# K and Q features of the last batch as one maximum on VectorE, and places of work in half scan units

## The chip, the cores and the metric

The kernel runs on one core of a Trainium2 chip. The metric is the device time of one execution in microseconds (us). The time before is 770.85 us, the median of 3 runs (770.3 to 774.05).

## What is computed

Two residual layers over 4 batches of 1024 tokens with 256 channels, in fp32. Layer 0 normalises x, runs a selective state scan with 16 states per channel, and a gated feed-forward net with ternary weights of width 1024 beside it. Layer 1 normalises again, runs linear attention with 16 heads of 16 (a feature map elu + 1 on Q and K), and a gated net with ternary weights of width 704. Cut to what matters:

```python
def _L1_attn_ref(x, wq, bq, wk, bk, wv, bv, wo, bo):
    Q = _heads(x @ wq.T + bq, B, S)
    K = _heads(x @ wk.T + bk, B, S)
    V = _heads(x @ wv.T + bv, B, S)
    Q = jax.nn.elu(Q) + 1.0
    K = jax.nn.elu(K) + 1.0
    KV = jnp.einsum('bhsd,bhse->bhde', K, V)
    QKV = jnp.einsum('bhsd,bhde->bhse', Q, KV)
    K_sum = jnp.sum(K, axis=-2)
    QK_sum = jnp.einsum('bhsd,bhd->bhs', Q, K_sum)
    out = QKV / (QK_sum[..., None] + 1e-08)
    out = out.transpose(0, 2, 1, 3).reshape(B, S, D_MODEL)
    return out @ wo.T + bo
xn = _layernorm(x, axis=-1)
x = x + _L0_attn_ref(xn, ...) + _L0_ffn_ref(xn, ...)
xn = _layernorm(x, axis=-1)
x = x + _L1_attn_ref(xn, ...) + _L1_ffn_ref(xn, ...)
```

With k for K before the feature map, elu(k) + 1 = max(k, 0) + exp(min(k, 0)), and also max(k + 1, exp(min(k, 0))).

## The kernel before

**Tiling.** A batch has two halves j of 512 tokens and two groups c of 128 channels. The states are spread over partitions: a scan unit is one instruction of 128 partitions (32 channels by 4 states) over 512 tokens. 2 halves x 2 groups x 4 state blocks x 4 channel blocks make UNITS = 64 units per batch and 256 in all. For unit n, ScalarE makes the decay exp(a dt) in a PSUM bank (decay, line 625, RING = 3 banks xr), POOL the input b x dt x u (into_state, L972, 4 buffers), VectorE scans in place (scan, L1163), copies the last column (L1179, first half only) and multiplies with C (product, L1180); TensorE sums the states of four units into y (reduce, L1470). ScalarE's decay of unit n waits for the product of unit n-3. dt and dt x u are spread over the partitions by DMA on SP's queue (time_steps, L562).

**Order of the work.** Each of the five engines runs one list of instructions in order and waits on semaphores. The list is written by a loop over SLOTS = 364 places. In each place an engine issues its scan step and then the other steps whose place is due, in the order in which they stand in the loop. The places are tables at the head of the file (A_ for ScalarE, G_ for POOL, V_ for VectorE, P_ for TensorE), one list for the first batch, one for both middle ones and one for the last; a place counts units from the start of the step's own batch, and `due` (L260) finds the steps of a place. Places of the last batch from 64 on lie behind the last scan unit; there the tables set only the order within an engine. This part is called the tail.

**Other steps.** Layer 0's net: wide matmuls into the PSUM tile pa (wide, L1388, called by up0, gated0, up1 and gated1: four fp16 matmuls each), Tanh on ScalarE (tanh0, L634; tanh1, L659), gate0 (L1186) and times_gate0 (L1193) on VectorE, gate1 (L1200) for layer 1, a high and a low fp16 part on ScalarE and POOL (high0 L650, low0 L985, high1 L663, low1 L991), and down0 (L1489 and L1485) into pz. add_y (L1209) and add_down (L1215) add y and pz to x. Then layer 1: to_tokens (L1502), tokens1 (L753), squares (L677), rstd on POOL (L919 to L927), normalise1 (L667), to_channels1 (L1511), parts1_of (L766, L767), low_part1 (L953). Attention: kv_proj (L1522 to L1525), k_parts on ScalarE, kv_sum (L1543) into pz, head_blocks (L1224 to L1231), q_proj (L1552), q_feature on ScalarE, q_sum on POOL (L998), denominators (L1564), attend (L1575), reciprocals (L1238), divide (L1248), back (L1585), attended (L806), outputs1 (L1598, L1602), add_out (L1258) and the store.

**Feature maps.** k_parts(m, t) for batch m and token tile t writes two terms, max(k, 0) and exp(min(k, 0)), to k_all (Relu of -k at L777, Relu of k at L778, copy of V at L779, Exp at L782), and kv_sum multiplies both terms with V, four fp32 matmuls per tile. q_feature(m, n) writes Relu(-q) to q_min (L797), Relu(q) to qf (L799) and Exp in place (L802); POOL adds the two. The PSUM banks px and, in the tail, also the three of xr, go round among the users in the order of their places (X_USERS, x_free); pz likewise (z_free). ScalarE's last read of a K or Q bank (kv_read, q_read) frees it.

```python
            for n in range(SLOTS):
                scan(n)
                for s in range(S0):
                    for b in due(n, V_GATE0, s):
                        gate0(b, s)
                product(n - 1)
```

In the texts below, a step is named by its function with batch and number in brackets, as down0(3, 2).

## Time and profile before

| | |
|---|---|
| median of 3 runs | 770.85 us |
| the profiled execution | 773.34 us |
| its span, first to last instruction | 771.7 us |
| busy: TensorE, VectorE, ScalarE, POOL | 677.9, 643.0, 546.3, 564.8 us |
| mean granted TensorE clock, share of full | 0.949 |
| first and last scan start | 33.4 us, 691.0 us |

The profile is of one execution. The busy time of an engine is the sum of its instructions; matmul ends are modelled, and in the records one instruction can begin before the last has ended, so starts tell the pace better than durations. A fp32 matmul appears as two records. The idle time before an instruction stands in brackets with the instruction that released it.

### The profile page before, as it was taken

What the parts mean: (1) busy time and instruction counts of PE and PEld (TensorE: products, weight loads), DVE (VectorE), ACT (ScalarE), POOL (GpSimd) and SP (SyncE); (2) the same over time, 40 slices, a digit from 0 to 9 for tenths busy, and PEclk for the clock granted to TensorE, in tenths of its full rate; (3) what the DMA queues carried; (4) which work ended last, traced back from release to release, by engine and by line L of the source; (5) the groups of instructions that cost most, each with busy time, mean ns of one, the idle gap of its engine ahead of it and who ended that gap; (6) DMA issues with size and microseconds to landing.
All of it is one profiled execution on the core that took longest, in us unless ns stands there. A gap on an engine that the chain in (4) does not pass through costs nothing.

```text
span 771.7 us, 10992 instructions
## 1 busy us (share of the span) xinstructions
PE 677.9 (88%) x3066; PEld 296.1 (38%) x3066; DVE 643.0 (83%) x962; ACT 546.3 (71%) x1129; POOL 564.8 (73%) x523
## 2 busy tenths in 40 slices
PE   4447659688979999999989999999899999998998
PEld 2112113234434444435434553334335543343563
DVE  3998999999997988899999998989999999972131
ACT  4764665688997855779998874987997647665530
POOL 2476788996978885796989886878888875942230
PEclk9957569889999999999999999999999999999999
DMA  9733345245333260436241524336042615000001
GB/s 324 221 116 69 95 109 115 58 110 123 96 63 91 72 149 20 111 99 152 75 105 64 136 69 96 87 97 163 16 112 64 170 27 124 15 14 1 1 2 54
DMA packets 40770, 71.04 MB, mean 92 GB/s; under 512 B 3907, under 2 KB 10374, under 8 KB 40710
## 3 DMA queue, kind: packets, MB, share of 16 engines
q1 hardware_dynamic: 38406, 66.15, 34.0%
q10 hardware_dynamic: 2304, 4.20, 1.4%
q8 instruction: 25, 0.41, 0.2%
q14 instruction: 35, 0.29, 0.1%
HBM read 32.06 MB, written 4.72 MB: 48 GB/s over the span
## 4 chain that ended last, share of the span: by engine, by line
PE 42%; POOL 15%; issue 13%; ACT 13%; DVE 11%; DMA 3%; SPq 2%; DVEq 0%; ACTq 0%; POOLq 0%
PE pa L1388 11%; POOL b_ring L972 7%; DVE xr L1163 6%; PE y L1470 3%; PE px L1602 3%; PE pz L1489 3%; ACT junk L677 2%; PE px L1598 2%; PE px L1525 2%; ACT xr L625 2%; PE pz L1485 2%; DMA dtb<-dtu 2%; DVE prod L1180 2%; PE px L1522 2%; PE pz L1543 2%
## 5 line engine op out<-in xcount | busy, mean ns | idle before, releaser
L972 POOL TENSOR_TENSOR b_ring<-dtb,bc 128x512 f32<-128x512 f32 x256 | 324.1, 1281 | 47.3 <-DVE xr L1163 30.7
L625 ACT ACTIVATE xr<-dtb,small 128x512 f32<-128x512 f32 x256 | 175.7, 689 | 58.9 <-DVE prod L1180 52.9
L1163 DVE TENSOR_TENSOR_SCAN xr<-xr,carry,b_ring 128x512 f32<-128x512 f32 x128 | 163.9, 1281 | 12.3 <-ACT xr L625 12.2
L1180 DVE TENSOR_TENSOR prod<-xr,bc 128x512 f32<-128x512 f32 x256 | 173.1, 677 | 0.2 <-PE y L1470 0.2
L1163 DVE TENSOR_TENSOR_SCAN xr<-xr,b_ring 128x512 f32<-128x512 f32 x128 | 156.6, 1223 | 11.5 <-ACT xr L625 6.5
L1388 PE MATMUL pa<-wide,q_w 128*128 128x512 f16 (+1 forms) x384 | 95.6, 380 | 8.4 <-DVE th L1186 2.8
L991 POOL TENSOR_TENSOR hid_raw<-th,hid_raw 128x512 f16<-128x512 f32 (+1 forms) x48 | 55.4, 1158 | 48.8 <-ACT hid_raw L663 48.8
L1470 PE MATMUL y<-prod,small 128*32 128x512 f32 x512 | 75.5, 664 | 6.4 <-DVE prod L1180 6.0
L985 POOL TENSOR_TENSOR hid<-th,hid 128x512 f16<-128x512 f32 x48 | 55.6, 1161 | 26.4 <-ACT hid L650 26.4
L1388 PE MATMUL pa<-xh,q_up 128*128 128x512 f16 x128 | 51.6, 403 | 24.2 <-DVE th L1186 22.5
L1200 DVE SCALAR_TENSOR_TENSOR th<-th,pa 128x512 f32<-128x512 f32 (+1 forms) x48 | 32.6, 679 | 39.4 <-PE pa L1388 19.8
L1388 PEld LDWEIGHTS pa<-wide,q_w 128*128 128x128 f16 (+1 forms) x384 | 34.9, 100 | 69.9 <-issue 32.9
L634 ACT ACTIVATE th<-pa,scale_sb 128x512 f32<-128x512 f32 x64 | 43.5, 680 | 25.2 <-PE pa L1388 25.0
L1388 PE MATMUL pa<-xh,q_gate 128*128 128x512 f16 x128 | 53.4, 417 | 5.6 <-ACT hid L645 3.3
L659 ACT ACTIVATE th<-pa 128x512 f32<-128x512 f32 (+1 forms) x48 | 28.3, 590 | 41.1 <-PE pa L1388 33.5
L1388 PE MATMUL pa<-xl,q_gate 128*128 128x512 f16 x128 | 53.3, 416 | 0.0
L1388 PE MATMUL pa<-xl,q_up 128*128 128x512 f16 x128 | 51.1, 399 | 0.0
L1186 DVE SCALAR_TENSOR_TENSOR th<-th,pa 128x512 f32<-128x512 f32 x64 | 43.2, 676 | 5.3 <-ACT th L634 5.3
L1489 PE MATMUL pz<-hid,q_down 128*128 128x512 f16 x192 | 44.1, 379 | 0.9 <-DVE xc L1215 0.9
L1193 DVE TENSOR_TENSOR th<-th,pa 128x512 f32<-128x512 f32 x48 | 32.6, 678 | 6.8 <-PE pa L1388 6.5
L1602 PE MATMUL px<-hid_raw,q_w 128*128 128x512 f16 x156 | 37.1, 379 | 0.0
L1543 PEld LDWEIGHTS pz<-vx,k_all 128*128 128x128 f32 x256 | 32.4, 191 | 9.2 <-issue 6.1
(197 smaller groups left out, 1209.5 us busy)
## 6 DMA issues: line engine op xcount, KB each, us to landing
bc<-bc_scratch SPq DMA_DIRECT2D x64, 256.0 KB, 3.2
dtb<-dt_sb SPq DMA_DIRECT2D x64, 256.0 KB, 4.2
dtb<-dtu SPq DMA_DIRECT2D x64, 256.0 KB, 4.9
xtok<-in_x_tok SPq DMA_DIRECT2D x8, 512.0 KB, 5.7
xc<-in_x_cm SPq DMA_DIRECT2D x8, 512.0 KB, 6.5
out_cm<-xc ACTq DMA_DIRECT2D x16, 256.0 KB, 2.0
wide<-in_w SPq DMA_DIRECT2D x2, 704.0 KB, 11.8
hid_raw<-in_w_up SPq DMA_DIRECT2D x1, 1024.0 KB, 8.1
```

The costliest lines, as they stand in the source:

```text
L625: nc.scalar.activation(xr[:, n % RING, :], dtb[:, 0, slot, :], ACT.Exp, scale=a_neg[:, k:k + 1]).then_inc(a_done, 1)
L634: nc.scalar.activation(th0[:, s % 2, :], pa[:, 0, :], ACT.Tanh, scale=scale_sb[:, 0, 0:1])\
L972: nc.gpsimd.tensor_tensor(out=b_ring[:, n % BRING, :], in0=dtb[:, 1, slot, :], in1=bc[:, 0, nb, :], op=ALU.mult).then_inc(b_done, 1)
L985: nc.gpsimd.tensor_tensor(out=hid0[:, slot0(s), 1, :], in0=th0[:, s % 2, :], in1=hid0[:, slot0(s), 0, :], op=ALU.subtract).then_inc(lo0_do ...
L991: nc.gpsimd.tensor_tensor(out=hid1[0:rows, s, 1, :], in0=th1[0:rows, s % 2, :], in1=hid1[0:rows, s, 0, :], op=ALU.subtract).then_inc(lo1_d ...
L1163: nc.vector.tensor_tensor_scan(out=bank, data0=bank, data1=b_ring[:, n % BRING, :], initial=carry[:, v:v + 1] if j else 0.0, op0=ALU.mult, ...
L1180: nc.vector.tensor_tensor(out=prod[:, n % PROD, :], in0=xr[:, n % RING, :], in1=bc[:, 1, nb, :], op=ALU.mult).then_inc(prod_done, 1)
L1388: last = mm(bank[0:rows, :], w[:, k, f * P:f * P + rows], part[k], start=(n == 0), stop=(n == 2 * KC - 1))
L1470: last = mm(y[q * CB:(q + 1) * CB, :], reduce_w, prod[:, (4 * g + q) % PROD, :], start=False, stop=(g % 4 == 3), tile_position=(0, q * CB))
L1489: last = mm(pz[:, :], q_down[:, i, cut], hid0[:, slot0(s), w, :], start=(i == 0 and w == 0), stop=False)
L1543: last = mm(kv_cols[c], k_all[:, term, t % 2, c * P:(c + 1) * P], vx[:, t % 2, c, :], start=False, stop=(t % (NT // 2) == NT // 2 - 1 and ...
L1602: last = mm(bank[:, :], q_w3[0:rows, f, c * P:(c + 1) * P], hid1[0:rows, j * FT1 + f, w, :], start=False, stop=(f == FT1 - 1 and w == 1))
```

## The change

The K and Q features of the last batch (Q: all four parts; K: token tiles 4 to 7) are made as one maximum by VectorE out of PSUM, max(k + 1, exp(min(k, 0))). ScalarE no longer writes the Relu of k and q there, kv_sum does one term for those tiles in place of two, POOL's q_sum is gone for that batch, and the bank is freed by VectorE's step. A function k_sum for POOL is added, and no tile is given to it. All places are counted in half units (BATCH_SLOTS = 128 per batch, SLOTS = 728): ScalarE's and POOL's scan steps and VectorE's scan are issued in even places, VectorE's product(n-1) at the start of the odd place behind scan(n), and every table of places is new. The reduce is issued every eighth place.

```diff
+def k_by(m, t):
+    return "DVE" if m == NBATCH - 1 and t >= NT // 2 else "PE"
+def q_by(m, n):
+    return "DVE" if m == NBATCH - 1 else "POOL"
...
+BATCH_SLOTS = 2 * UNITS
+SLOTS = 728
...
-V_TIMES0 = of((4, 10, 13, 14, 25, 29, 31, 34, 38, 45, 57, 62),
-    (1, 10, 14, 17, 27, 30, 35, 45, 46, 49, 58, 61),
+V_TIMES0 = of((8, 23, 28, 32, 50, 57, 62, 69, 81, 89, 115, 124),
+    (3, 21, 29, 35, 55, 60, 69, 90, 94, 101, 115, 123),
...
-V_OUT = of((101, 108, 112, 118),
-    (105, 108, 112, 118),
-    (132, 140, 143, 146))
+V_OUT = of((202, 217, 226, 238),
+    (211, 217, 225, 238),
+    (278, 281, 285, 290))
...
-G_LOW0 = of((4, 10, 14, 15, 27, 28, 30, 37, 43, 53, 61, 62),
-    (5, 12, 16, 23, 29, 30, 42, 45, 50, 55, 61, 61),
+G_LOW0 = of((7, 22, 33, 36, 54, 58, 62, 72, 87, 103, 119, 125),
+    (6, 22, 33, 49, 59, 62, 86, 93, 97, 106, 122, 125),
...
-G_PART1 = of((47, 49, 76, 76),
+G_PART1 = of((92, 101, 156, 158),
...
-V_DOWN = of((34, 38, 66, 69),
-    (35, 38, 66, 69),
-    (36, 38, 64, 68))
+V_DOWN = of((67, 76, 133, 138),
+    (70, 77, 133, 139),
+    (70, 88, 126, 138))
+V_K = of((108, 109, 116, 125, 149, 157, 167, 174),
+    (102, 108, 121, 126, 149, 158, 178, 180),
+    (118, 119, 119, 121, 151, 165, 171, 175))
+V_Q = of((140, 145, 203, 205),
+    (125, 145, 187, 220),
+    (134, 163, 190, 202))
...
@@ scalar: k_parts, q_feature, the loop
-                nc.scalar.activation(k_all[:, 0, t % 2, :], bank[:, 0:H], ACT.Relu)
+                if k_by(m, t) != "DVE":
+                    nc.scalar.activation(k_all[:, 0, t % 2, :], bank[:, 0:H], ACT.Relu)
...
-                nc.scalar.activation(qf[:, c, halves(j, c)], bank[:, :], ACT.Relu,
-                                     bias=cols[:, 2, c:c + 1]).then_inc(q_read, 1)
+                if q_by(m, n) != "DVE":
+                    nc.scalar.activation(qf[:, c, halves(j, c)], bank[:, :], ACT.Relu, bias=cols[:, 2, c:c + 1])\
+                        .then_inc(q_read, 1)
...
-                decay(n + LEAD)
+                if n % 2 == 0:
+                    decay(n // 2 + LEAD)
...
@@ vector
+                nc.vector.tensor_scalar(cols[:, 5, :], cols[:, 2, :], 1.0, None, ALU.add)
...
+            def k_max(m, t):
+                if k_by(m, t) != "DVE":
+                    return
+                dve.wait_ge(ke_done, 8 * m + t + 1)
+                nc.vector.scalar_tensor_tensor(out=k_all[:, 0, t % 2, :], in0=x_bank("kv", m, t)[:, 0:H], scalar=1.0,
+                                               in1=k_all[:, 1, t % 2, :], op0=ALU.add, op1=ALU.max).then_inc(kd_done, 1)
+            def q_max(m, n):
+                if q_by(m, n) != "DVE":
+                    return
+                c, j = n % 2, n // 2
+                dve.wait_ge(qe_done, 4 * m + n + 1)
+                dve.wait_ge(setup_dve, 1)
+                nc.vector.scalar_tensor_tensor(out=qf[:, c, halves(j, c)], in0=x_bank("q", m, n)[:, :],
+                                               scalar=cols[:, 5, c:c + 1], in1=q_min[:, :],
+                                               op0=ALU.add, op1=ALU.max).then_inc(qf_done, 1)
...
             for n in range(SLOTS):
-                scan(n)
+                if n % 2 == 0:
+                    scan(n // 2)
+                else:
+                    product(n // 2 - 1)
                 for s in range(S0):
                     for b in due(n, V_GATE0, s):
                         gate0(b, s)
-                product(n - 1)
...
@@ tensor: x_free, kv_sum, the loop
                     elif what == "kv":
-                        pe.wait_ge(kv_read, 8 * m + k + 1)
+                        if k_by(m, k) == "DVE":
+                            pe.wait_ge(kd_done, k_count("DVE", m, k))
+                        else:
+                            pe.wait_ge(kv_read, 8 * m + k + 1)
...
+                by = k_by(m, t)
+                if by == "DVE":
+                    pe.wait_ge(kd_done, k_count(by, m, t))
...
+                terms = 2 if by == "PE" else 1
                 for c in range(KC):
-                    for term in range(2):
+                    for term in range(terms):
...
-                if n % 4 == P_REDUCE % 4 and 0 <= n - P_REDUCE - 4 < NBATCH * UNITS:
-                    reduce((n - P_REDUCE - 4) // 4)
+                if n % 8 == P_REDUCE % 8 and 0 <= n - P_REDUCE - 8 < NBATCH * BATCH_SLOTS:
+                    reduce((n - P_REDUCE - 8) // 8)
```

The order of TensorE's steps at the end, that the new tables give (numbers of the last batch; reduce by its own number):

```
before: ... reduce 62, q_proj 0, gated1 1, up1 2, down0 2, gated1 2, reduce 63, down0 3, up1 3, to_tokens 2, to_tokens 3, gated1 3, up1 4, gated1 4, up1 5, gated1 5, to_channels1 2, to_channels1 3, q_proj 1, kv_proj 4, up1 6, gated1 6, q_proj 2, kv_proj 5, kv_proj 6, kv_sum 4, up1 7, kv_proj 7, kv_sum 5, kv_sum 6, gated1 7, up1 8, kv_sum 7, q_proj 3, ...
after:  ... reduce 62, q_proj 0, gated1 1, kv_sum 3, up1 2, gated1 2, down0 2, down0 3, reduce 63, to_tokens 2, up1 3, to_tokens 3, gated1 3, up1 4, gated1 4, up1 5, gated1 5, to_channels1 2, to_channels1 3, q_proj 1, kv_proj 4, up1 6, kv_proj 5, up1 7, kv_sum 4, kv_sum 5, gated1 6, kv_proj 6, gated1 7, up1 8, kv_proj 7, q_proj 2, kv_sum 6, kv_sum 7, q_proj 3, ...
```

## Rows read from the trace of the kernel before

**Rows 1.** Windows by stage: us, busy (x) of PE, PEld, DVE, ACT, POOL; PEclk; DMA; GB/s.

```profile
33.00:192.00 159.00, 109.45 (x410) 35.94 (x411) 148.09 (x209) 104.15 (x209) 128.72 (x118) 0.76 0.41 101
192.00:371.00 179.00, 169.94 (x791) 75.08 (x789) 160.21 (x240) 142.44 (x305) 144.36 (x132) 0.99 0.40 99
371.00:532.00 161.00, 156.29 (x754) 70.84 (x754) 148.77 (x221) 132.72 (x283) 132.93 (x124) 1.00 0.38 95
532.00:693.00 161.00, 153.66 (x741) 68.92 (x740) 149.16 (x226) 116.39 (x233) 126.91 (x112) 1.00 0.28 70
693.00:772.00 79.00, 71.93 (x334) 37.40 (x332) 17.96 (x34) 31.00 (x73) 20.94 (x21) 1.00 0.04 14
```

**Rows 2.** Who waited for whom, VectorE, 33 to 693 us: total, times, longest.

```profile
DVE xr L1163 <- ACT xr L625: 18.8, 23, 3.1
...
DVE xr L1163 <- POOL b_ring L972: 3.6, 5, 1.3
```

**Rows 3.** Timeline of VectorE: scans that waited for POOL (start us, us, ..., [idle before]).

```profile
234.18 1.23 DVE L1163 TENSOR_TENSOR_SCAN xr<-xr,b_ring 128x512 f32<-128x512 f32 x1 [0.99 <-POOL b_ring L972]
...
366.04 1.23 DVE L1163 TENSOR_TENSOR_SCAN xr<-xr,b_ring 128x512 f32<-128x512 f32 x1 [0.69 <-POOL b_ring L972]
...
531.00 1.23 DVE L1163 TENSOR_TENSOR_SCAN xr<-xr,b_ring 128x512 f32<-128x512 f32 x1 [1.28 <-POOL b_ring L972]
```

**Rows 4.** Timeline of VectorE: scans that waited for ScalarE.

```profile
290.18 1.29 DVE L1163 TENSOR_TENSOR_SCAN xr<-xr,carry,b_ring 128x512 f32<-128x512 f32 x1 [3.09 <-ACT xr L625]
...
555.60 1.23 DVE L1163 TENSOR_TENSOR_SCAN xr<-xr,b_ring 128x512 f32<-128x512 f32 x1 [1.03 <-ACT xr L625]
...
681.04 1.29 DVE L1163 TENSOR_TENSOR_SCAN xr<-xr,carry,b_ring 128x512 f32<-128x512 f32 x1 [1.08 <-ACT xr L625]
```

**Rows 5.** Timeline of VectorE: steps that waited for TensorE.

```profile
65.58 0.69 DVE L1193 TENSOR_TENSOR th<-th,pa 128x512 f32<-128x512 f32 x1 [1.44 <-PE pa L1388]
...
321.76 0.69 DVE L1193 TENSOR_TENSOR th<-th,pa 128x512 f32<-128x512 f32 x1 [1.64 <-PE pa L1388]
...
341.06 0.75 DVE L1258 SCALAR_TENSOR_TENSOR xc<-px,small,xc 128x512 f32<-128x512 f32 x1 [1.08 <-PE px L1602]
...
486.19 0.69 DVE L1193 TENSOR_TENSOR th<-th,pa 128x512 f32<-128x512 f32 x1 [1.48 <-PE pa L1388]
...
667.99 0.75 DVE L1258 SCALAR_TENSOR_TENSOR xc<-px,small,xc 128x512 f32<-128x512 f32 x1 [0.74 <-PE px L1602]
```

**Rows 6.** Groups by line, 700 to 772 us: xcount | busy us, mean ns | idle.

```profile
L1200 DVE SCALAR_TENSOR_TENSOR th<-th,pa 128x512 f32<-128x512 f32 x7 | 4.8, 686 | 25.1 <-ACT th L659 13.2 <-PE pa L1388 11.8
...
L998 POOL TENSOR_TENSOR wide<-wide,q_min 128x512 f32<-128x512 f32 x3 | 3.8, 1267 | 4.2 <-ACT q_min L802 4.2
...
L799 ACT ACTIVATE wide<-xr,small 128x512 f32<-128x512 f32 x2 | 1.4, 698 | 0.0
...
L778 ACT ACTIVATE k_all<-xr 128x256 f32<-128x256 f32 x3 | 1.1, 381 | 0.0
```

**Rows 7.** Timeline of TensorE: one kv_sum of the last batch, and what follows it.

```profile
724.84 1.05 PE L1543 MATMUL pz<-vx,k_all 128*128 128x129 f32 x8
725.73 1.03 PE L1388 MATMUL pa<-wide,q_w 128*128 128x512 f16 x4
```

**Rows 8.** Timeline of VectorE and TensorE in the tail.

```profile
695.53 0.75 DVE L1215 SCALAR_TENSOR_TENSOR xc<-pz,sdown,xc 128x512 f32<-128x512 f32 x1 [2.03 <-PE pz L1485]
...
708.46 1.89 PE L1388 MATMUL pa<-wide,q_w 128*64 128x512 f16 x8 [2.01 <-ACT th L659]
...
711.67 1.09 PE L1511 MATMUL xr<-small,hid_raw 128*128 128x128 f32 x8 [1.33 <-ACT hid_raw L667]
```

**Rows 9.** Timeline of TensorE: the low projection at both clocks, and the pace's return.

```profile
60.14 3.70 PE L1404 MATMUL pz<-xs,small 128*96 128x512 f32 x4 [3.26 <-ACT xh L714]
...
66.06 0.38 PE L1388 MATMUL pa<-xh,q_up 128*128 128x512 f16 x1
...
567.74 1.88 PE L1404 MATMUL pz<-xs,small 128*96 128x512 f32 x4
```

More of the change, by code:

```diff
@@ L42 @@
 RAW1 = FT1 * H
-SMALL = (P, CB, P, HPC, KC * NQ * NSB, KC * (RANK + 2 * NS), H, 5 * KC)
+SMALL = (P, CB, P, HPC, KC * NQ * NSB, KC * (RANK + 2 * NS), H, 6 * KC)
 SMALL_W = sum(SMALL)
@@ new lines @@
+A_NORM0 = of((-64, -64, 2, 3),
+    (-59, -56, 8, 9),
+    (-62, -57, 2, 5))
+A_PARTS0 = of((-54, -48, 4, 15),
+    (-52, -47, 11, 13),
+    (-51, -45, 10, 25))
+A_LOW = of((-40, 22),
+    (-42, 26),
+    (-32, 29))
+A_SP = of((-32, -22, 28, 30),
+    (-33, -24, 32, 34),
+    (-28, -22, 32, 38))
+A_LN = of((-14, 51),
+    (-16, 50),
+    (-15, 51))
+A_TOK = of((77, 82, 139, 140),
+    (87, 91, 138, 141),
+    (87, 91, 133, 133))
+A_NORM1 = of((89, 89, 146, 146),
+    (95, 95, 146, 146),
+    (94, 94, 139, 139))
@@ L253 @@
+P_SUM1 = of((1,),
     (0,),
     (0,))
-P_DOWN = of((30, 33, 66, 67),
-    (33, 35, 64, 66),
-    (33, 36, 63, 67))
+P_DOWN = of((63, 70, 131, 135),
+    (66, 70, 129, 134),
+    (66, 72, 128, 128))
 def due(n, places, i):
-    return [b for b in range(NBATCH) if UNITS * b + places[b][i] == n]
+    return [b for b in range(NBATCH) if BATCH_SLOTS * b + places[b][i] == n]
 def users(*steps):
-    order = sorted((UNITS * b + p, rank, n, name, b) for rank, (name, places) in enumerate(steps)
+    order = sorted((BATCH_SLOTS * b + p, rank, n, name, b) for rank, (name, places) in enumerate(steps)
@@ L992, in low1, with k_sum @@
                                         in1=hid1[0:rows, s, 0, :], op=ALU.subtract).then_inc(lo1_done, 1)
+            def k_sum(m, t):
+                if k_by(m, t) != "POOL":
+                    return
+                pool.wait_ge(ke_done, 8 * m + t + 1)
+                nc.gpsimd.tensor_tensor(out=k_all[:, 0, t % 2, :], in0=k_all[:, 0, t % 2, :], in1=k_all[:, 1, t % 2, :],
+                                        op=ALU.add).then_inc(kp_done, 1)
             def q_sum(m, n):
+                if q_by(m, n) != "POOL":
+                    return
                 c, j = n % 2, n // 2
@@ L1078, in _ @@
                         q_sum(m, p)
+                for t in range(NT):
+                    for m in due(n, G_K, t):
+                        k_sum(m, t)
         @block.vector
@@ L1300, in _ @@
                         add_down(b, k // 2, k % 2)
+                for t in range(NT):
+                    for m in due(n, V_K, t):
+                        k_max(m, t)
+                for p in range(4):
+                    for m in due(n, V_Q, p):
+                        q_max(m, p)
                 for m in due(n, V_BLOCKS, 0):
@@ L1722 @@
     small += [by_chunk(a[k]) for k in ("L0_attn_b_dt_out", "L0_attn_D", "L1_attn_bq", "L1_attn_bo")]
-    small.append(np.zeros((P, KC)))
+    small.append(np.zeros((P, 2 * KC)))
     arrays = {
```

355 lines of the change are left out of this document (173 added, 182 removed).

## The prediction

> **What bounds the kernel now.** I read the busy time of each engine by stage first [rows 1]. The reader is to see five stages: the first batch's 64 scan units (33 to 192 us), the same for the second, third and fourth batch, and a tail from 693 us, when the last scan is done. VectorE is busy 148.1 of 159 us in the first stage, then 160.2 of 179, 148.8 of 161 and 149.2 of 161. It idles 10.9, 18.8, 12.2 and 11.8 us, 53.7 us in all. TensorE idles 50 us in the first stage, at a mean clock of 0.76, but only 9.1, 4.7 and 7.3 us in the next three, 21.1 us together. So from 192 us on two engines are nearly full at once, and in the first stage VectorE alone sets the pace. The tail is TensorE's: 71.9 of 79 us, the last 3 us of which are the final store.
>
> Next the waits of VectorE before 693 us [rows 2]. The scan waits 18.8 us for ScalarE's decay into its bank (23 times) and 3.6 us for POOL's product. No wait is large, and none is the chain's; the time is in some thirty places of 0.6 to 3 us. What the change can win there is the sum of such places, place by place.
>
> **The places of work.** A place was a unit's number, now it is a half unit. I wrote out by hand, from the tables and the loops of issue, the order of each engine's steps before and after, and compared. PE keeps its order best: no step of it is more than one reduce (four units) away, and most pairs are only swapped with a neighbour. ScalarE has 78 steps one unit earlier and 50 one later, POOL is shuffled most. All the scan work is the same; only its order changes. On VectorE two things are new: product(n-1) stands in the odd half unit, ahead of what is placed there, and 52 steps that could not stand between scan(n) and product(n-1) now do, while 25 of the 64 gate0 left that spot.
>
> Where the waits of before were, the new order reads so. POOL: the scans at 234.18, 366.04 and 531.00 waited 0.99, 0.69 and 1.28 us behind a run of two to four POOL steps (in the first case low0(1,1), low1(0,4), and low_part1 (0,2) and (0,3), in brackets the batch and the number); each run is now split by a unit, the longest on POOL falls from four steps to three. 3.0 us go [rows 3]. ScalarE: at 290.18 a part of normalise0 of batch 2 moves behind decay 100 (two activations of 128x256, which I put at 1.0 of the 3.09 us); at 555.60 parts0(3,2) leaves the front of decay 203 (1.03 us); at 681.04 k_parts(3,2) leaves that of decay 252, though tanh0(3,15) takes its place (1.08 us). 3.1 us go [rows 4]. Steps that wait for TensorE: times_gate0 at 321.76 and 486.19 stands behind one more scan and its matmuls earlier (1.64 and 1.48 us), at 65.58 it also moves one product later (1.44 us), and three add_out, one in each of three batches, of which 341.06 and 667.99 are the first and the last, now have a scan in front of them (1.08 to 0.74, together some 2.7 us). 7.3 us go [rows 5]. The rest stays: the scan at 635 us still stands behind store2.0, the gates at 221, 243, 388 and 652 us keep their neighbours.
>
> That is 13.4 us of 53.7. I do not take all. TensorE has only 21.1 us of idle time against VectorE's 42.8 in the last three stages [rows 1], half as much, so a VectorE wait removed there is worth about a half: 6.7 us. And a reshuffled order makes waits that the trace of before cannot show. Its bounds: nothing new (the full 13.4 us gained), or as many new waits as old ones went and half as many again (6.7 us lost). I take 6.0 us of gain, near the halved sum, since the runs of steps on ScalarE and POOL in one unit became shorter (units with four or more on ScalarE from 17 to 10).
>
> **K and Q as a maximum, in the last batch.** q_feature loses its second Relu (0.698 us) four times, POOL's q_sum (1.27 us) goes four times, k_parts loses its Relu (0.38 us) for the four last tiles [rows 6]. VectorE gets four maxima of 128x512 out of PSUM (0.69 us, the gate1 row) and four of 128x256; for those the trace has no row, and the bounds are half and all of 0.69 us, I take 0.4. Where: all eight are issued in the tail, after scan 255, where VectorE is busy 18 of 79 us [rows 1]. So they cost the scan nothing, and 4.4 us of VectorE work are covered by TensorE's 72 us. If that cover were gone they would cost 4.4 us. The Trainium skill ("VectorE: DVE Perf Modes", the errata section) prices a VectorE step from PSUM at 120 cycles plus its columns at 0.96 GHz, an estimate of 0.39 us for 256 columns and 0.66 for 512; the row has 0.69, and with the page's figures the sum would be the same, as the work is covered.
>
> On the path is TensorE's share: kv_sum does one term in place of two for four tiles, 8 fp32 matmuls less. Four of them (eight records) take 0.89 us from 724.84 to 725.73 [rows 7], so 8 x 0.22 = 1.8 us go from an engine that is the bound there. The new waits: kv_sum and the reuse of the PSUM bank wait for VectorE, not ScalarE. Queued behind k_max(3,4) are gate1(3,5), q_max(3,1), k_max(3,5); I count 0.5 us of stall at kv_sum(3,5), as its K parts now come after q_feature(3,1) on ScalarE and it stands two steps earlier on PE. Two more columns of the small inputs (1 KB) and one VectorE step of 128x2 in setup cost nothing: VectorE waits there for rstd0 of the first tokens, which comes from POOL. If that cover were gone, it would be below the 0.38 us that 256 columns take on ScalarE.
>
> **The tail's new order.** Before, gated1(3,2) and reduce(63) stood between down0(3,2) and down0(3,3), and up1(3,3) in front of to_tokens(3,2). They hid add_down's 0.75 us. Now down0(3,3) follows down0(3,2) at once and waits for add_down(3,2), about 0.85 us. Then reduce(63), and to_tokens(3,2) waits for add_y and add_down(3,3), 0.69 + 0.75 us. The layer norm behind it (four accumulating copies, squares, rstd, four normalisations) had 2.0 and 1.3 us of TensorE idle time [rows 8]; it now starts later against the same cover (up1 and gated1 of 3, 4 and 5), and I count waits of 0.5, 2.1 and 0.8 us. New idle: 0.85 + 1.45 + 3.4 + 0.5 = 6.2, against 3.3 before, so +2.9 us. With the 1.8 us of matmuls less, the tail is 1.1 us longer; bounds -1.8 (all of it hidden) and +4.
>
> **Sum.** -6.0 + 1.1 = -4.9 us, on a span of 771.7, 766.8; with the 1.6 us around it the profiled execution would be 768.4 against 773.34. That execution stood 2.5 us above the median of 770.85, so the median becomes 766.0 us.
>
> **The rivals.** *Nothing measurable:* the order changes in both directions and new waits replace those listed; the tail's loss and the matmuls cancel. For it: PE's order hardly changes and PE is 94 to 97% full. Against: the first stage has PE idle and VectorE waits of 0.8 to 1.8 us. With 2 of the 6 us left it would give 770.85 + 1.1 - 2 = 770.
>
> *The tail's waits lower TensorE's clock (slower):* at 60.14, after 3.26 us of idle time, four fp32 matmul records of 512 columns took 3.70 us, the 1.2 GHz level; the same step at 567.74, with no wait, took 1.88 us, the 2.4 GHz level [rows 9]. Before, the gaps of 2.0 and 1.3 us in the tail left the granted clock at 1.00. In the new order the waits in front of up1(3,5) and to_channels1(3,2), 2.1 and 0.8 us, come after 0.85, 1.45 and 0.5 us within 15 us. It decides if they run together into a piece as long as the one at 60.14. There the full pace was back at 66.06, 6 us later, so the loss is 3 us each time; for two falls 6, plus the waits themselves coming out at their bound of +4, and no scan gain: 770.85 + 10 = 781, with one fall and half the scan's gain 770.85 + 3 + 4 - 3 = 775. The Trainium skill ("TensorE: Matmul & The Clock Gate", Part 1) says that the array's clock is halved when the engine has lately been idle and is given back after it was busy. By that rule this rival decides; the trace agrees at 60.14 us.
>
> *The maxima do not stay beside other work:* each is in the chain from K's projection to kv_sum, and head_blocks is behind them. It would add at most 4 x 0.4 us, 768, and is within the forecast's own range; I give it 0.1 of the forecast's 0.50.
>
> *It doesn't do what it says:* k_by gives VectorE the tiles 4 to 7 alone, and POOL's k_sum never runs; so the change of engine touches only the tail, 1.8 us of TensorE work. That is certain from the diff, and the forecast has it.
>
> **How the numbers follow.** About 0.5% (3.85 us) is what a measurement of this kernel can tell from no change. The forecast of a net gain in the places has 0.50, its own range 758 to 767. Nothing measurable has 0.28, 767 to 774.7. The tail with its clock has 0.12 and a scan that lost more than it won (half of the loss bound, 3.4 us, plus the tail's 1.1, 775.4) has 0.10. Faster 0.50, same 0.28, slower 0.22. The range leaves out a tenth on each side: 757.5, near the bound of the full 13.4 us, to 776.
>
> **What would show it.** Right: the three POOL and three ScalarE waits and the add_out waits gone, VectorE's idle time before the last scan at some 45 us in place of 53.7, the last scan near 685 us in place of 691; kv_sum of the last four tiles at 0.45 us; TensorE's idle time in the tail at 6 us with waits for VectorE at down0(3,3) and to_tokens(3,2). Wrong: VectorE's idle time unchanged under other names, or the last scan at 690 us or later; a tail as short as before less 1.8 us, if the waits that I counted don't come; or a granted clock below 1 after 690 us.

## The result: the changed kernel is 1.5% slower

The changed kernel takes 783.02 us (median of 4 runs, 781.44 to 784.74) beside 771.31 us for the kernel before (4 runs, 770.3 to 774.05): ratio 1.0151, 95% interval 1.0121 to 1.0181. It is 11.7 us slower. The forecast was 766.0 us with a range up to 776, so the result lies outside the range and on the other side of no change.

The profiled execution took 783.05 us, its span is 781.4 us. The busy time by stage, cut at about the same units of work as [rows 1] (columns as there):

```profile
33.00:191.00 158.00, 103.14 (x408) 35.23 (x409) 148.30 (x207) 104.34 (x210) 129.68 (x119) 0.85 0.41 104
191.00:371.00 180.00, 169.81 (x797) 74.75 (x799) 161.61 (x241) 141.87 (x301) 143.31 (x131) 1.00 0.40 96
371.00:537.00 166.00, 157.64 (x751) 70.62 (x752) 150.11 (x224) 132.68 (x284) 131.53 (x122) 0.99 0.37 92
537.00:701.00 164.00, 153.53 (x740) 68.55 (x739) 148.35 (x223) 116.38 (x234) 128.30 (x113) 1.00 0.28 70
701.00:781.40 80.40, 71.25 (x321) 35.65 (x319) 22.92 (x43) 28.71 (x67) 16.54 (x17) 1.00 0.04 14
```

The reader is to see that no engine has more work before the tail. In the four scan stages VectorE is busy 608.4 us beside 606.2, and idle 59.6 us in place of 53.7; the last scan starts at 698.74 us in place of 691.03. So 7.7 us of the 9.7 between the two spans were lost before the tail, and 2.0 in it. The starts of the same scan in both traces say where. The changed kernel is ahead by 1.0 us at scan 64, behind by 0.9 at scan 128, by 5.4 at scan 192 and by 7.7 at scan 255. TensorE's granted clock in the second to fourth stages is 1.00, 0.99 and 1.00, beside 0.99, 1.00 and 1.00 before, so the change spends no more time at the lower clock there than the kernel before.

Not all of the loss is waiting. From the first to the last scan start VectorE issues the same 888 instructions in both traces; its idle time rises from 53.7 to 58.6 us and its busy time from 604.0 to 607.1. The 3.1 us are small amounts in many steps (a gate0 occupies 0.612 us in place of 0.595); what causes them was not isolated.

The waits of VectorE before 701 us, in groups as in [rows 2]:

```profile
DVE xr L1207 <- ACT xr L652: 21.5, 29, 1.9
DVE th L1244 <- PE pa L1463: 8.3, 6, 1.9
...
DVE th L1244 <- ACT th L686: 2.2, 2, 1.9
DVE th L1237 <- PE pa L1463: 1.9, 5, 0.7
DVE xr L1207 <- POOL b_ring L1002: 1.5, 1, 1.5
```

L1207 is the scan, L652 the decay, L1230 gate0, L1237 times_gate0, L1244 gate1, L1463 the wide matmuls, L661 and L686 the Tanh of layer 0 and of layer 1, L1002 POOL's input of the scan. The scan's waits for POOL fell from 3.6 us in five places to 1.5 in one, and times_gate0's for TensorE from 6.5 to 1.9. The scan's waits for ScalarE rose from 18.8 us in 23 places to 21.5 in 29. Taken instruction by instruction (waits of 0.3 us or more, scans 0 to 255), 51 waits of 47.8 us became 55 of 51.0 us. Waits of 24.3 us stood in front of instructions that don't wait any more, and waits of 29.7 us stand in front of others that had not waited; the 21 that are in both fell from 23.5 to 21.4 us.

All eleven waits that the prediction called gone by their start times [rows 3 to 5] are gone, but for 0.38 us at one times_gate0. The twelfth, the add_out of the middle batch that it counts without a time, kept 0.54 of its 0.84 us. What the prediction didn't see is what stands beside them:

```profile
288.25 0.69 DVE L1244 SCALAR_TENSOR_TENSOR th<-th,pa 128x512 f32<-128x512 f32 x1 [1.94 <-ACT th L686]
288.86 1.28 DVE L1207 TENSOR_TENSOR_SCAN xr<-xr,carry,b_ring 128x512 f32<-128x512 f32 x1
...
539.26 1.23 DVE L1207 TENSOR_TENSOR_SCAN xr<-xr,b_ring 128x512 f32<-128x512 f32 x1 [1.53 <-POOL b_ring L1002]
...
564.36 1.23 DVE L1207 TENSOR_TENSOR_SCAN xr<-xr,b_ring 128x512 f32<-128x512 f32 x1 [0.96 <-ACT xr L652]
...
694.38 1.29 DVE L1207 TENSOR_TENSOR_SCAN xr<-xr,carry,b_ring 128x512 f32<-128x512 f32 x1 [1.35 <-ACT xr L652]
```

This is the timeline of VectorE in the changed kernel. Scan 100 (at 288.86) lost its wait of 3.09 us [rows 4], and the gate in front of it got one of 1.94 us for a Tanh on ScalarE. Scan 193 lost 1.28 us [rows 3], and scan 194 (at 539.26) waits 1.53 us for POOL. Scan 203 lost 1.03 us, and scan 204 (at 564.36) waits 0.96. Scan 252 lost 1.08 us, and scan 254 (at 694.38) waits 1.35. Four of the removed waits came back within two units.

The largest single loss is 3.7 us between scans 144 and 152. This chain stands there, ScalarE's timeline first, then TensorE's with one window of it, then VectorE's:

```profile
410.23 0.42 ACT L710 ACTIVATE xtok<-xtok 128x256 f32<-128x256 f32 x1 [2.19 <-DMA xtok<-in_x_tok]
...
411.04 0.67 ACT L757 ACTIVATE dt_sb<-pz,small 128x512 f32<-128x512 f32 x1
```
```profile
411.85 1.09 PE L1486 MATMUL pz<-lbc,small 64*128 64x512 f32 x2 [1.70 <-ACT dt_sb L757]
412.88 1.31 PE L1545 MATMUL y<-prod,small 128*32 128x512 f32 x8
414.12 0.61 PE L1463 MATMUL pa<-xh,q_gate 128*128 128x512 f16 x1
414.52 0.63 PE L1463 MATMUL pa<-xl,q_gate 128*128 128x512 f16 x1
...
414.00:416.00 2.00, 2.00 (x9) 0.97 (x6) 1.77 (x4) 1.72 (x6) 2.00 (x3) 0.50 0.02 4
```
```profile
412.32 1.23 DVE L1207 TENSOR_TENSOR_SCAN xr<-xr,b_ring 128x512 f32<-128x512 f32 x1 [1.14 <-ACT xr L652]
...
422.05 0.69 DVE L1230 SCALAR_TENSOR_TENSOR th<-th,pa 128x512 f32<-128x512 f32 x1 [1.77 <-ACT th L661]
```

sums0(3,0) (L710) stands ahead of the step inputs of batch 2 in ScalarE's new list, and its tokens had not landed. Behind its 2.19 us stand step_inputs(2,2), for which TensorE waits 1.70 us, and decay 147, for which the scan waits 1.14. Then the matmuls start 0.40 to 0.43 us apart, where they start 0.22 us apart at the full clock: the pace of 1.2 GHz (granted clock 0.50), up to about 417 us. How much of the 3.7 us this one step is, sum_back shows below.

In the tail TensorE's timeline shows the waits that the prediction counted:

```profile
705.89 2.75 PE L1564 MATMUL pz<-hid,q_down 128*128 128x512 f16 x12 [0.94 <-DVE xc L1259]
...
713.03 0.66 PE L1577 MATMUL px<-small,xc 128*128 128x128 f32 x4 [1.68 <-DVE xc L1259]
...
716.49 1.89 PE L1463 MATMUL pa<-wide,q_w 128*128 128x512 f16 x8 [0.64 <-ACT th L686]
719.93 1.89 PE L1463 MATMUL pa<-wide,q_w 128*64 128x512 f16 x8 [1.56 <-ACT th L686]
722.62 1.09 PE L1586 MATMUL xr<-small,hid_raw 128*128 128x128 f32 x8 [0.80 <-ACT hid_raw L694]
...
732.06 1.09 PE L1625 MATMUL pz<-vx,k_all 128*128 128x129 f32 x8
732.99 1.03 PE L1463 MATMUL pa<-wide,q_w 128*128 128x512 f16 x4
```

0.94, 1.68, 0.64, 1.56 and 0.80 us, 5.6 together, against 3.3 before [rows 8]. L1564 is down0(3,3), L1577 to_tokens(3,2), L1586 to_channels1(3,2). Two tiles of kv_sum take 0.93 us (732.06 to 732.99), where one took 0.89 [rows 7]. The first maximum of K, in VectorE's timeline:

```profile
728.97 0.42 DVE L1266 SCALAR_TENSOR_TENSOR k_all<-xr,k_all 128x256 f32<-128x256 f32 x1 [8.46 <-ACT k_all L810]
```

### The profile page after: what moved, and what is told of

It reads as the page before. It is cut to its first block, busy times and chain, and to the rows that moved or that the text cites. A ratio compares the mean times of both kernels' runs of the same rounds, so it can differ in the third digit from the quotient of the medians.

```text
span 781.4 us, 10961 instructions
## 1 busy us (share of the span) xinstructions
PE 672.4 (86%) x3050; PEld 292.8 (37%) x3050; DVE 650.5 (83%) x971; ACT 543.6 (70%) x1121; POOL 559.9 (72%) x519
## 4 chain that ended last, share of the span: by engine, by line
PE 46%; POOL 13%; issue 12%; ACT 10%; DVE 10%; DMA 4%; SPq 3%; ACTq 0%; DVEq 0%; POOLq 0%
PE pa L1463 12%; POOL b_ring L1002 7%; DVE xr L1207 5%; PE pz L1564 4%; PE y L1545 4%; PE px L1684 3%; PE pz L1560 3%; PE px L1600 3%; PE pz L1625 2%; PE px L1597 2%; DMA dtb<-dtu 2%; DVE prod L1224 2%; ACT xr L652 2%; PE px L1680 2%; POOL hid L1015 1%
## 5 line engine op out<-in xcount | busy, mean ns | idle before, releaser
L1002 POOL TENSOR_TENSOR b_ring<-dtb,bc 128x512 f32<-128x512 f32 x256 | 324.5, 1281 | 61.7 <-DMA dtb<-dtu 37.6
L652 ACT ACTIVATE xr<-dtb,small 128x512 f32<-128x512 f32 x256 | 175.9, 689 | 73.0 <-DVE prod L1224 58.4
L1207 DVE TENSOR_TENSOR_SCAN xr<-xr,carry,b_ring 128x512 f32<-128x512 f32 x128 | 164.1, 1282 | 13.2 <-ACT xr L652 10.5
L1207 DVE TENSOR_TENSOR_SCAN xr<-xr,b_ring 128x512 f32<-128x512 f32 x128 | 156.6, 1223 | 13.4 <-ACT xr L652 11.0
L1463 PE MATMUL pa<-wide,q_w 128*128 128x512 f16 (+1 forms) x384 | 95.5, 380 | 7.3 <-DVE th L1230 2.6
L1545 PE MATMUL y<-prod,small 128*32 128x512 f32 x512 | 72.0, 636 | 12.6 <-DVE prod L1224 11.0
L1463 PE MATMUL pa<-xh,q_up 128*128 128x512 f16 x128 | 51.8, 405 | 29.0 <-DVE th L1230 25.4
L1463 PE MATMUL pa<-xh,q_gate 128*128 128x512 f16 x128 | 53.1, 415 | 9.5 <-DVE th L1237 6.4
L1463 PEld LDWEIGHTS pa<-wide,q_w 128*128 128x128 f16 (+1 forms) x384 | 34.9, 100 | 65.9 <-issue 30.2
L661 ACT ACTIVATE th<-pa,scale_sb 128x512 f32<-128x512 f32 x64 | 43.6, 681 | 18.0 <-PE pa L1463 14.2
L1463 PE MATMUL pa<-xl,q_gate 128*128 128x512 f16 x128 | 52.6, 411 | 0.0
L1244 DVE SCALAR_TENSOR_TENSOR th<-th,pa 128x512 f32<-128x512 f32 (+1 forms) x48 | 32.6, 678 | 23.6 <-PE pa L1463 14.1
L1463 PE MATMUL pa<-xl,q_up 128*128 128x512 f16 x128 | 51.8, 405 | 0.0
L1230 DVE SCALAR_TENSOR_TENSOR th<-th,pa 128x512 f32<-128x512 f32 x64 | 43.2, 676 | 6.0 <-ACT th L661 5.9
L1564 PE MATMUL pz<-hid,q_down 128*128 128x512 f16 x192 | 44.1, 379 | 3.2 <-POOL hid L1015 2.3
L686 ACT ACTIVATE th<-pa 128x512 f32<-128x512 f32 (+1 forms) x48 | 28.1, 586 | 18.5 <-PE pa L1463 17.1
L690 ACT ACTIVATE hid_raw<-th 128x512 f16<-128x512 f32 (+1 forms) x48 | 29.8, 622 | 12.8 <-DVE th L1244 12.8
L1463 PEld LDWEIGHTS pa<-xh,q_up 128*128 128x128 f16 x128 | 13.0, 102 | 64.0 <-issue 54.5
```

Source lines behind the costliest of these rows:

```text
L652: nc.scalar.activation(xr[:, n % RING, :], dtb[:, 0, slot, :], ACT.Exp, scale=a_neg[:, k:k + 1]).then_inc(a_done, 1)
L661: nc.scalar.activation(th0[:, s % 2, :], pa[:, 0, :], ACT.Tanh, scale=scale_sb[:, 0, 0:1])\
L1002: nc.gpsimd.tensor_tensor(out=b_ring[:, n % BRING, :], in0=dtb[:, 1, slot, :], in1=bc[:, 0, nb, :], op=ALU.mult).then_inc(b_done, 1)
L1207: nc.vector.tensor_tensor_scan(out=bank, data0=bank, data1=b_ring[:, n % BRING, :], initial=carry[:, v:v + 1] if j else 0.0, op0=ALU.mult, ...
L1230: nc.vector.scalar_tensor_tensor(out=slot, in0=slot, scalar=1.0, in1=pa[:, 0, :], op0=ALU.add, op1=ALU.mult).then_inc(t1_done, 1)
L1463: last = mm(bank[0:rows, :], w[:, k, f * P:f * P + rows], part[k], start=(n == 0), stop=(n == 2 * KC - 1))
```

## The experiments

Kernels with old places have them doubled, in the changed kernel's half units. A step on VectorE that stood behind product(n-1) takes the odd place. All ratios are against the kernel before, run on the same chip in between.

**The two halves of the change: max_only and places_only.** In max_only the tables are the old ones, and the maxima stand in the tail.

```diff
-A_SUM0 = of((-96, -96, 0, 0),
-    (-93, -93, -7, -4),
-    (-96, -89, -22, -19))
+A_SUM0 = of((-96, -96, 0, 0),
+    (-94, -92, -8, -4),
+    (-92, -92, -24, -22))
...
```

> The old places, each written as twice its number (VectorE's steps other than gate0 at the odd half unit behind the product, so that every engine keeps its old order), with the new maxima for K and Q put into VectorE's tail. If the new places are what costs (the theory), this is as fast as before or faster: 771.3 less up to 1.8 us of TensorE work in the tail, 769 to 771. If the maxima, their waits or the half units as such cost (the rival), it is slower than before by 5 us or more, about 776 to 783.

771.31 us (10 runs), ratio 0.9999 (0.9975 to 1.0023): as fast as before, without the gain of up to 1.8 us that was hoped for.

places_only keeps the new tables and gives every K and Q feature back to TensorE's two terms and to POOL:

```diff
-    return "DVE" if m == NBATCH - 1 and t >= NT // 2 else "PE"
+    return "PE"
-    return "DVE" if m == NBATCH - 1 else "POOL"
+    return "POOL"
```

> The new places with the old features: ScalarE writes both terms, kv_sum does both, POOL adds Q. If the places cost, it stays as slow as the changed kernel or a little slower, 782 to 785 us. If the maxima cost, it goes back to 771 to 774 us.

786.73 us, ratio 1.0178 (1.0133 to 1.0223), above the expected 782 to 785. The places are the whole loss. The maxima and the half-unit loop (with product in the odd place) change nothing that can be measured with the old order. With the new order the profile gives the maxima 3.4 us: from the start of the last scan to the end of the span is 86.1 us in places_only and 82.7 in the changed kernel. The ratios of these two don't separate (1.0178 and 1.0151, the intervals overlap).

**One step back: sum_back.** sums0(3,0) behind the step inputs of batch 2.

```diff
-    (-96, -89, -22, -19))
+    (-92, -89, -22, -19))
```

> The changed kernel with one number back: ScalarE's first half of the token sums of batch 3 at place -92 (twice the old one) in place of -96. In the changed kernel it stood ahead of two step_inputs and two decays and waited 2.2 us for the load of xtok at 410 us, and the scan lost 3.7 us there against before. If that one step is the cause of this loss, the kernel takes 2 to 4 us less, 779 to 781 us, and the loss between scans 144 and 152 is gone. If the loss there has another cause, or is made up for elsewhere, 782 to 784 us.

782.66 us, ratio 1.0134 (1.0094 to 1.0175); beside the changed kernel's 1.0151 that can't be told from nothing. In the trace the loss between scans 144 and 152 fell from 3.7 to 1.7 us, and TensorE kept its pace there. It is not gone, so the step is not the whole cause. Two other kernels with the new order there and the step unchanged, places_only and tail_back, also kept the full clock in that stretch, and lost 2.7 and 2.6 us. So of the 3.7 us about 1.0 goes with the lower clock and about 1.0 with the step; 1.7 stay without a cause. But by scan 80, long before the edited step, this kernel had lost 1.6 us more than the changed one. TensorE's timeline of sum_back there, with a window of 1 us (granted clock third from the end):

```profile
225.30 0.58 PE L1463 MATMUL pa<-xh,q_up 128*128 128x512 f16 x1 [1.94 <-ACT th L686]
225.67 0.63 PE L1463 MATMUL pa<-xl,q_up 128*128 128x512 f16 x1
...
225.20:226.20 1.00, 0.90 (x3) 0.38 (x4) 1.00 (x3) 1.00 (x3) 1.00 (x1) 0.57 0.29 43
```

and of the changed kernel:

```profile
225.24 0.38 PE L1463 MATMUL pa<-xh,q_up 128*128 128x512 f16 x1 [1.93 <-ACT th L686]
225.45 0.38 PE L1463 MATMUL pa<-xl,q_up 128*128 128x512 f16 x1
...
225.20:226.20 1.00, 0.96 (x5) 0.33 (x5) 1.00 (x3) 1.00 (x3) 1.00 (x1) 1.00 0.34 49
```

The gap is the same, 1.94 and 1.93 us; behind it the granted clock is 0.57 and the matmuls start 0.4 us apart in the one, 1.00 and 0.2 us in the other. So the one-profile account of an edit carries an error of this size. Two traces of one order can differ by more: max_only has the scan order of the kernel before, and starts its last scan 2.7 us earlier; at scan 80 it is 2.9 us ahead already. Against max_only's trace the changed kernel lost 10.4 us before the tail, against that of the kernel before 7.7.

**The tail's order back: tail_back.** The old order around down0(3,2), down0(3,3) and to_tokens(3,2), with the scan's new order (TensorE's part of the edit; VectorE and ScalarE follow it):

```diff
-    (66, 72, 128, 128))                                         # P_DOWN
+    (66, 72, 128, 130))
-    (108, 125, 128, 147, 153, 154, 177, 183, 204, 208, 220, 245))   # P_G1
+    (108, 125, 129, 147, 153, 154, 177, 183, 204, 208, 220, 245))
-    (105, 121, 126, 135, 151, 153, 170, 172, 183, 207, 210, 236))   # P_U1
+    (105, 121, 126, 131, 151, 153, 170, 172, 183, 207, 210, 236))
-    (85, 90, 130, 140))                                         # P_TOK
+    (85, 90, 131, 132))
```

> The changed kernel with the old order of the steps around down0(3,2) and down0(3,3) on TensorE, VectorE and ScalarE: gated1(3,2) and reduce 63 between the two, up1(3,3) ahead of to_tokens(3,2). If the exposed add_down steps are what the tail lost, TensorE's idle time there falls from about 6 to 3 us and the kernel takes 2 to 3 us less, 780 to 781 us. If the layer norm behind it sets the end anyway, under 1 us less, 782 to 783 us.

782.22 us, ratio 1.0121 (1.0071 to 1.0171). By the ratio that is 2.3 us less than the changed kernel, but the intervals overlap. The tail from the last scan became 81.3 us in place of 82.7. The waits did shrink to one of 2.8 us, as the theory had it, but behind that one the clock fell. TensorE's timeline and a window:

```profile
718.93 3.49 PE L1463 MATMUL pa<-wide,q_w 128*64 128x512 f16 x8 [2.83 <-ACT th L686]
...
720.00:725.00 5.00, 5.00 (x18) 2.20 (x16) 0.00 (x0) 4.54 (x10) 2.53 (x3) 0.78 0.00 0
```

The same eight matmuls took 1.89 us in the changed kernel (at 719.93), so 1.6 us of the gain went to the lower clock. four_back, further on, has the same tail order and the same fall, behind the same 2.83 us.

**Cuts by place.** In seven kernels each step takes its new place if the mean of its old and new place, counted from the start of the kernel, lies on one side of a cut, and the old one on the other side. `of` takes four lists for that, one for each batch:

```diff
-def of(first, middle, last):
-    return first, middle, middle, last
+def of(*lists):
+    return lists
```

tail_new has the old order up to half unit 504 and the new one behind it, scan_new the opposite, and three_batches_new the new order up to 392:

> All lists in the old order up to place 504 (unit 252), the new order from there, on every engine, with the maxima. The changed kernel's tail was 2.0 us longer than that of before (82.7 against 80.7 us from the last scan's start) although 8 matmuls fewer run there. If the tail's loss is its own order's, this kernel has the scan of before and the tail of the change: 773 to 774 us. If the tail is only late because of what the scan left undone, 771 us.

> The other half: the new order up to place 504, the old order in the tail, with the maxima. If the places in the scan cost by themselves: last scan at 698 to 700 us as in the changed kernel, the tail 80 to 81 us, 779 to 781 us in all. If the loss in the scan needs the new order of the tail's steps, 772 to 775 us.

> The new order up to place 392 (unit 196, the end of the third batch's scan), the old order behind it. The trace of the changed kernel lost 1.9 us in the second batch's 64 units, 4.5 in the third's and 2.3 in the fourth's. If these are separate losses, each at its own places, the scan is late by 5.4 to 5.9 us at unit 192 and stays so: 776.5 to 778 us. If an earlier loss only uses up slack that would be lost later anyway, it ends at 779 us or more; if the old order makes it up again, at 773 us or less.

Later the cuts at 128 and 256 followed, each from both sides:

> The changed kernel's places for steps up to half unit 128 (the first batch), the old ones doubled behind it; maxima as in the changed kernel. If the loss adds up by place: the offset at scan 64 was 1.2 us against the kernel with the old places, so 772.5. If it is only fit: anywhere, with jumps behind unit 64 where the two orders meet.

> New places up to half unit 256 (two batches), old ones behind. Adding up: between 771.3 and the 777.7 of three batches; by the scan offsets at unit 128 (3.6 us against the old places) 774.9.

> The complement: old places up to half unit 256, new ones behind. Adding up: with two_batches_new it makes the changed kernel's loss of 11.7 us in all, so 783.0 - 3.6 = 779.4. Fit: the meeting of the two orders costs by itself, as it did in the kernel with only the last list new (795.5), and it lies above 783.

> Old places up to half unit 128, new ones behind. Adding up: 783.0 - 1.2 = 781.8. Fit: above 783.

| cut (half units) | new up to it | new behind it | sum of the two losses |
|---|---|---|---|
| 128 | 771.50 us, 0.9996 (0.9979 to 1.0013) | 783.43 us, 1.0144 (1.0114 to 1.0174) | 1.40% |
| 256 | 776.11 us, 1.0041 (1.0021 to 1.0061) | 780.70 us, 1.0122 (1.0093 to 1.0150) | 1.63% |
| 392 | 777.72 us, 1.0080 (1.0051 to 1.0108) | not run | |
| 504 | 782.11 us, 1.0119 (1.0063 to 1.0176) | 773.15 us, 1.0017 (0.9993 to 1.0042) | 1.36% |
| none | 783.02 us, 1.0151 (1.0121 to 1.0181) | | 1.51% |

At each cut the two sides add up to the whole within their intervals. So the loss belongs to stretches of the order and not to how they meet. Of the numbers expected by adding up, 773 to 774 (tail_new) and 776.5 to 778 (three_batches_new) held. The other five missed by 1.0 to 1.6 us, first_batch_new downwards and the rest upwards: 772.5 for 771.50, 774.9 for 776.11, 779.4 for 780.70, 779 to 781 for 782.11 and 781.8 for 783.43. This last lies above 783, where the rival, fit, had it; but the kernel before took 772.23 us beside it, and by the ratio it is 782.4.

The first batch's new order costs nothing. In the left column the next three stretches cost about 0.4% each (0.45, 0.39 and 0.39), some 3 us. The right column gives 0.22% for the second batch and 1.05% for the third and fourth together; a difference of two such ratios is known to 0.3 to 0.6%, so the sizes of single stretches are rough. The tail's order costs 0.17 to 0.32%, at the edge of what is measured: tail_new's own interval holds no loss. The traces are sharper. From the last scan to the end, all eight kept traces with the new tail order and the maxima take 82.7 us, to 0.04, and all five with the old one (max_only among them) 80.1. Against these 2.6 us, tail_new's scans from 240 on gain 0.9 us, which fits the four matmuls of up1(3,2) that moved from there into the tail.

**Several late steps back: step_back, three_back, four_back.**

```diff
-    (-10, 8, 52, 87))            # G_STEP, in step_back, three_back and four_back
+    (-14, 8, 52, 87))
-    (-96, -89, -22, -19))        # A_SUM0, in three_back and four_back
+    (-92, -89, -22, -19))
-    (15, 29, 39, 39, 63, 65, 71, 91, 101, 107, 121, 121))   # G_LOW0, as above
+    (15, 29, 39, 39, 59, 62, 71, 91, 101, 107, 121, 121))
```

> The changed kernel with one place back: POOL's time_step(3,0) at -14 (its old place doubled) in place of -10, so that the dt x u of the fourth batch starts to spread some two units earlier. Theory (single local waits, each of which costs what it shows): the loss of 1.6 us between scans 192 and 194 (1.53 us of POOL's wait for dtb, 1.58 us on ScalarE) goes, the last scan starts 1.6 us earlier and the time falls from 783.0 to 781.4. Rival (the offset belongs to the fit of the orders as a whole, so a wait removed is given back within a few units): no wait at scan 193, the last scan start unchanged within 0.5 us, 783.0.

783.02 us, ratio 1.0147 (1.0115 to 1.0180): nothing, as the rival had it. But the wait at scan 194 did not go either, so it did not test the two against each other; ScalarE's decay waited 1.98 us for dtb and the scan 1.53. SP's queue of step_back shows why (start and duration of the steps that issue the loads):

```profile
519.22 1.05 SPq L589 DMA_DIRECT2D dtb<-dtu  x1
525.38 1.17 SPq L574 DMA_DIRECT2D bc<-bc_scratch  x2
526.65 0.55 SPq L589 DMA_DIRECT2D dtb<-dt_sb  x1
```

dtu is ready earlier, and its first quarter goes out at 519.22 us in place of 522.34. The other three quarters stand in SP's queue behind states(3,0,2) (bc, at 525.38 us, and 525.75 in the changed kernel). The step that the theory took for the late one was not the one that ended the wait.

> The changed kernel with three late steps of the fourth batch back in their old places: sums0(3,0) behind the inputs of batch 2 (-96 to -92), time_step(3,0) (-10 to -14), POOL's low0(3,4) and low0(3,5) (63, 65 to 59, 62) ahead of down0(3,0), which waited 1.49 us for them. Theory of local waits: 2.0 us (as the run with sums0 alone showed at scans 144 to 152) + 1.6 + 1.6 = 5.2 us, 777.8. Rival, given back: the places where the waits were are free of them, and the last scan starts less than 2 us earlier, 781 to 783.

780.66 us, ratio 1.0117 (1.0093 to 1.0142). The last scan starts 2.6 us earlier than in the changed kernel (5.1 us behind the kernel before in place of 7.7). The wait at down0(3,0) is gone, the jump at scans 144 to 152 is 1.7 us in place of 3.7, the wait at scan 194 stays. By ratio 2.6 us came back of the 5.2 that the theory of local waits summed; without the 1.6 us of the step that proved not to be the cause the sum is 3.6. The intervals of this kernel and the changed one overlap, and 0.7 of the 2.6 us in the trace stood at scan 128 already, ahead of the edited steps.

> The same three steps back, and the old order around down0(3,2), down0(3,3) and to_tokens(3,2) at the start of the tail as well. Local waits: 5.2 us and the 1.5 us by which that order shortened the tail before (82.7 to 81.2 us), 776.3. Given back: 780 to 782. In either case above the kernel before, as batches 1 and 2 keep their new order.

778.90 us, ratio 1.0096 (1.0072 to 1.0120): with 11 edited places of the tail besides, 4.2 us of the 11.7 are back; its interval ends just below the changed kernel's. It lies between the two expectations (776.3, and 780 to 782), and is still slower than the kernel before, as expected.

**Parts of the order that don't belong together: pool_new and last_new.** pool_new has the old places for all engines but POOL, last_new the old lists of the first and middle batches with the new list of the last.

> All old places, with the maxima, but POOL's tables the new ones. POOL was reordered most, and in the changed kernel down0 waited for POOL's low0 (0.80 and 1.49 us), which it never did before, and POOL itself waited 32 us for the spread of dt x u (11 before). If POOL's order is a main cause, 3 us or more slower than the same kernel with old POOL places, 774 to 777 us. If POOL has slack, as its 72% of busy time says, 770 to 772 us.

803.83 us, ratio 1.0412 (1.0363 to 1.0461), where 774 to 777 was expected if it mattered. POOL's order alone, against the others' old one, costs 32 us. POOL is busy 70% of the span. The scan's waits in its trace:

```profile
DVE xr L1207 <- ACT xr L652: 29.1, 30, 4.2
...
DVE xr L1207 <- POOL b_ring L1002: 3.3, 2, 2.8
```

and ScalarE's in the same stretch:

```profile
ACT th L661 <- POOL hid L1015: 12.3, 8, 2.7
```

For POOL's own product the scan waits only 3.3 us, beside 3.2 in max_only. It waits 29.1 us for ScalarE's decay, beside 16.7. Tanh (L661) waits 12.3 us for POOL's low0, which frees its buffer, and the decays stand behind it in ScalarE's queue. That is the largest rise, but not all: VectorE's idle time between the first and the last scan is 78.4 us beside 51.7, so 12.4 of 26.7 us are the decay, 5.4 more are gate0's waits for Tanh. TensorE's clock fell besides:

```profile
540.00:725.00 185.00, 163.17 (x748) 72.69 (x746) 157.47 (x226) 119.40 (x238) 130.27 (x116) 0.94 0.26 64
```

The granted clock is 0.94 in the last scan stage, where it is 1.00 in max_only. How much of the 32 us that is, no run separates.

> The kernel with the maxima, and the new places for the last batch alone (the lists of the first and of the middle batches are the old ones doubled). The steps of the last list begin in batch 2, with the inputs and sums of batch 3. Local waits: up to scan 144 nothing, then 3.7 us (sums0(3,0) ahead of the inputs), 1.6 us at scan 193, 1.6 us at down0(3,0), and 2.6 us in the tail: 771.3 + 9.5 = 780.8, of which some is won back as in the changed kernel, where batch 3 lost 2.3 us in all: 771.3 + 3.7 + 2.3 + 2.6 = 779.9. Rival: what loses is the new order of all engines in the middle batches; then last_new lies near 774 to 776.

795.48 us, ratio 1.0304 (1.0276 to 1.0332), a miss of 15 us on the theory's own number, and of 20 on the rival's 774 to 776. Up to scan 152 nothing is lost: the 3.7 us of sums0(3,0) don't come here, though its place is the new one. From there on 21.6 us go, in steps like this one in VectorE's timeline:

```profile
484.86 1.29 DVE L1207 TENSOR_TENSOR_SCAN xr<-xr,carry,b_ring 128x512 f32<-128x512 f32 x1 [4.90 <-ACT xr L652]
```

Here too the clock takes part: it is 0.98 and 0.97 in the third and fourth stages, beside 1.00 in max_only.

A cut in time leaves each stretch with one order, except around the cut. A cut by list does not: from batch 2 on, steps of the last list (old or new) run among those of the middle list for the whole of a batch. That the mixed stretch is what costs is argued from the two kinds of cut; it was not isolated.

## Why the prediction was wrong

**The scan term is the step that failed.** It stood at -6.0 us and the new order costs some 9: by the cuts up to 504, 1.19% of 771.8, 9.2 us (4.9 to 13.6), by the traces 7.7 against the kernel before and 10.4 against max_only. The part that read which waits vanish held: all eleven went (0.38 us of one stayed), and with others 24.3 us of waits in all, more than the 13.4 listed. What failed is the price of the new ones. I bounded them by "as many new waits as old ones went and half as many again", an end from which I then stepped away for a reason that decides nothing: fewer units with four steps or more on ScalarE. The trace shows 29.7 us new for 24.3 gone, a fifth more than an even trade. The bound on the loss (6.7 us) was too near as well: it was worked out from the 13.4 us listed and not from all waits that could move, and it had no term for the 3.1 us by which the same instructions took longer.

**Halving for TensorE** had no gain to act on. In the last three scan stages its idle time rose from 21.1 to 29.0 us, while its busy time stayed (479.9 and 481.0 us): it waited for others more. What the prediction named as proof against itself, a last scan at 690 us or later, is what came.

**The maxima.** k_max was put at 0.4 us and takes 0.42; kv_sum was put at 0.45 us a tile and takes 0.93 for two. They cost the scan nothing. But their 1.8 us did not shorten the tail by that: max_only is equal to the kernel before, its tail 80.1 us beside 80.7. TensorE's busy time there fell by 1.2 us (72.7 beside 73.9), and its idle time rose by 0.7: in max_only kv_sum waits 0.32 us for a k_max, and q_proj 0.38 us for the q_max that frees its bank. The windows from the last scan to the end, of the kernel before, of max_only and of the changed kernel (columns as in [rows 1]):

```profile
691.03:771.70 80.67, 73.90 (x343) 38.31 (x341) 19.93 (x37) 31.76 (x75) 22.59 (x22) 1.00 0.04 17
```
```profile
688.30:768.50 80.20, 72.69 (x327) 36.52 (x325) 24.03 (x45) 29.05 (x67) 16.55 (x17) 1.00 0.04 17
```
```profile
698.74:781.40 82.66, 73.51 (x332) 36.72 (x330) 24.20 (x45) 30.72 (x70) 17.25 (x18) 1.00 0.04 13
```

**The tail** was put at +1.1 us and came out at +2.0 (the last row against the first). The waits were 5.6 us for a predicted 6.2, place by place within 0.6 us, and the 0.5 us at kv_sum didn't come. The idle time rose by 2.4 us (9.15 less 6.8), the busy time fell by only 0.4 and not by 1.8. The maxima with the old order took 1.2 off it (max_only); the new order gives 0.8 back (73.51 less 72.69), as more of TensorE's work is still to do when the last scan starts. That is up1(3,2): its four matmuls stand in the group that begins at 698.75 us, behind kv_sum(3,3) at 697.86, while before they stood in the group at 689.29, ahead of the last scan. So two things were sized wrongly in the tail, the 1.8 us, and this backlog at its start, which had no term. What the maxima are worth depends on the order: 0.6 us of the tail with the old one, 3.4 with the new one.

**The rivals.** The one with the right sign and cause, a scan that loses more than it wins, had a chance of 0.10 and a price of 3.4 us; it was mis-sized by more than two. The clock rival named a time near the result (781) by luck: the granted clock in the changed kernel's tail is 1.00, though the waits stood where it said. tail_back shows that the fall can come in the tail: there it stood behind 2.83 us of waiting. The Trainium skill ("TensorE: Matmul & The Clock Gate", Part 1) has the clock halved after the engine has idled; the trace agrees at 414.12 us, in the scan, and the tail's waits of 0.6 to 1.7 us left it at 1.00. "Nothing measurable" had the mechanism, new waits for old, and took it for about an even trade; what came is a net loss.

What is not settled: which waits make up the some 3 us of each of the three stretches, and why the same VectorE instructions occupy 3.1 us more. One wait was traced (sums0(3,0), about 1 us with the clock left out), one was tried and proved to be another (dtb), and three steps put back gave 2.6 us, not clear of noise.
